# Gate products of the second attention stage on fp16 halves, made by ScalarE and GpSimd

### Which function is being tuned?

```python
Q_char = _linear(char_emb, Wq_c, bq_c); K_sub = _linear(subword_emb, Wk_s, bk_s); V_sub = _linear(subword_emb, Wv_s, bv_s)
scores = jnp.einsum('bqh,bkh->bqk', Q_char, K_sub) * scale
char2sub = jnp.einsum('bqk,bkh->bqh', jax.nn.softmax(scores, axis=-1), V_sub)
...
sub2char = jnp.einsum('bqk,bkh->bqh', jax.nn.softmax(scores2, axis=-1), V_char)
gate_in = jnp.concatenate([char2sub, sub2char], axis=-1)
gate = jax.nn.sigmoid(jnp.einsum('blh,oh->blo', gate_in, Wg) + bg)
return gate * char2sub + (1 - gate) * sub2char
```

### What was edited?

The 512 turned values are now written by ScalarE scaled by 64, and a second activation of ScalarE rounds them to fp16 (high half). GpSimd subtracts the high half from the float32 values and writes the low half in fp16, as one instruction on 128x512 in every turn, between the normalisation steps of block b-2 and the scatters. TensorE's gate waits for the low half and runs 24 fp16 products in place of the 16 float32 instructions. `wg` is split into halves once, by VectorE, in turn 0 after the softmax. The scale is taken out in the tanh and in the residual sum. A semaphore of the first normalisation is merged into another. The diff is whole:

```diff
--- before.py
+++ after.py
@@ -1633,6 +1633,10 @@
             pr = sa("pr", [P, 2, P])
             prT = sa("prT", [P, 2, P])
             both = sa("both", [P, 2, 2, DC, P])
+            late = region(SHARED + WEIGHTS + STAGED, 41 * 1024)
+            both16 = late("c_both16", [P, 2, 2, 2 * DC, P], F16)
+            wg16 = late("c_wg16", [P, 2, 2 * DC, D], F16)
+            b_low = psem("c_blow")
             th = sa("th", [P, 2, DC, P])
             dif = sa("dif", [P, DC, P])
             res = sa("res", [P, DC, P])
@@ -1648,8 +1652,8 @@
             c_const, c_cast = sem("c_const"), psem("c_cast")
             yg_ld, x_ld, ctx_ld = [sem(f"c_gather{i}") for i in range(NY)], [sem(f"c_row{i}") for i in range(6)], load_sems("c_ctx")
             xs_st, scat = load_sems("c_xs_st"), [sem(f"c_scat{i}") for i in range(NS)]
-            x2_steps, x2_ready, n1_stat, n1_rstd, xn_ready, xt_done, xnT_ready = (psem(f"c_{n}") for n in (
-                "x2s", "x2", "n1stat", "n1rstd", "xn", "xt", "xnT"))
+            x2_steps, x2_ready, n1_rstd, xn_ready, xt_done, xnT_ready = (psem(f"c_{n}") for n in (
+                "x2s", "x2", "n1rstd", "xn", "xt", "xnT"))
             ts_done, tc_done, ts_out, tc_out, vs_done, vc_done, vs_ready, vc_ready = (psem(f"c_{n}") for n in (
                 "tsp", "tcp", "tso", "tco", "vsp", "vcp", "vs", "vc"))
             s_done, m_steps, m_ready, e_done, p_steps, p_ready, tp_done, pT_ready = (psem(f"c_{n}") for n in (
@@ -1765,7 +1769,7 @@
                 def norm1(b):
                     if inside(b):
                         p = b % 2
-                        pool.wait_ge(n1_stat, b + 1)
+                        pool.wait_ge(x2_steps, 3 * b + 3)
                         if due(b - 1):
                             pool.wait_ge(xn_ready, b - 1)
                         pool.tensor_scalar(rstd1[:, p, 0:1], mv1[:, p, 1:2], EPS, None, ALU.add).then_inc(n1_rstd, 1)
@@ -1785,6 +1789,14 @@
                         pool.tensor_tensor(rstd2[:, p, 0:1], rstd2[:, p, 0:1], minus_half[:, :], ALU.pow).then_inc(n2_rstd, 1)
                         pool.wait_ge(n2_rstd, b * 3 + 2)
                         pool.tensor_scalar(rstd2[:, p, 1:2], mv2[:, p, 0:1], rstd2[:, p, 0:1], -1.0, ALU.mult, ALU.mult).then_inc(n2_rstd, 1)
+
+                def low_both(b):
+                    if inside(b):
+                        pool.wait_ge(both_ready, 2 * b + 2)
+                        if due(b - 1):
+                            pool.wait_ge(gate_done, b - 1)
+                        pool.tensor_tensor(both16[:, b % 2, 1, :, :].rearrange("p c t -> p (c t)"), both[:, b % 2, :, :, :].rearrange("p d c t -> p (d c t)"),
+                                           both16[:, b % 2, 0, :, :].rearrange("p c t -> p (c t)"), ALU.subtract).then_inc(b_low, 1)
 
                 def scatter(b, k):
                     g, j, n = group_of[b]
@@ -1816,6 +1828,7 @@
                 gather(3)
                 for b in range(NB + 4):
                     norm2(b - 2)
+                    low_both(b - 1)
                     for c in turn.get(b, ()):
                         scatter(*c)
                     norm1(b + 2)
@@ -1886,7 +1899,12 @@
                         act.wait_ge(pv_done, b + 1)
                         if due(b - 1):
                             act.wait_ge(r_ready, b - 1)
-                        act.activation(both[:, b % 2, :, :, :].rearrange("p d c t -> p (d c t)"), psum[:, 5, :], ACT.Copy).then_inc(both_ready, 1)
+                        act.activation(both[:, b % 2, :, :, :].rearrange("p d c t -> p (d c t)"), psum[:, 5, :], ACT.Copy, scale=X_SCALE).then_inc(both_ready, 1)
+                        act.wait_ge(both_ready, 2 * b + 1)
+                        if due(b - 1):
+                            act.wait_ge(gate_done, b - 1)
+                        act.activation(both16[:, b % 2, 0, :, :].rearrange("p c t -> p (c t)"), both[:, b % 2, :, :, :].rearrange("p d c t -> p (d c t)"),
+                                       ACT.Copy).then_inc(both_ready, 1)
 
                 def gate(b):
                     if inside(b):
@@ -1894,7 +1912,8 @@
                         if due(b - 1):
                             act.wait_ge(r_ready, b - 1)
                         for c in range(DC):
-                            i = act.activation(th[:, b % 2, c, :], psum[:, 6, c * P:(c + 1) * P], ACT.Tanh, bias=bg[:, c:c + 1], scale=0.5)
+                            i = act.activation(th[:, b % 2, c, :], psum[:, 6, c * P:(c + 1) * P], ACT.Tanh, bias=bg[:, c:c + 1],
+                                               scale=0.5 / (X_SCALE * W_SCALE))
                         i.then_inc(th_ready, 1)
 
                 def normalise_x3(b):
@@ -2025,7 +2044,7 @@
                         pe.wait_ge(vs_ready, b + 1)
                         pe.wait_ge(vc_ready, b + 1)
                         if due(b):
-                            pe.wait_ge(both_ready, b)
+                            pe.wait_ge(both_ready, 2 * b - 1)
                         for d in range(2):
                             for c in range(DC):
                                 at = (d * DC + c) * P
@@ -2034,13 +2053,16 @@
 
                 def gate(b):
                     if inside(b):
-                        pe.wait_ge(both_ready, b + 1)
+                        pe.wait_ge(b_low, b + 1)
+                        if b == 0:
+                            pe.wait_ge(w_split, 6)
                         if due(b):
                             pe.wait_ge(x3_ready, b)
+                        parts = [(c, px, pw) for c in range(2 * DC) for px, pw in ((0, 0), (0, 1), (1, 0))]
                         for o in range(DC):
-                            for c in range(2 * DC):
-                                i = pe.matmul(psum[:, 6, o * P:(o + 1) * P], wg[:, c, o * P:(o + 1) * P], both[:, b % 2, c // DC, c % DC, :],
-                                              start=(c == 0), stop=(c == 2 * DC - 1))
+                            for k, (c, px, pw) in enumerate(parts):
+                                i = pe.matmul(psum[:, 6, o * P:(o + 1) * P], wg16[:, pw, c, o * P:(o + 1) * P], both16[:, b % 2, px, c, :],
+                                              start=(k == 0), stop=(k == len(parts) - 1))
                         i.then_inc(gate_done, 1)
 
                 def back(b):
@@ -2128,13 +2150,13 @@
                             dve.wait_ge(n1_rstd, 3 * (b - 1))
                         dve.scalar_tensor_tensor(out=ytmp[:, :], in0=yg[:, b % NY, 0, :], scalar=rw[:, 0:1], in1=x,
                                                  op0=ALU.mult, op1=ALU.add).then_inc(x2_steps, 1)
-                        dve.wait_ge(x2_steps, 2 * b + 1)
+                        dve.wait_ge(x2_steps, 3 * b + 1)
                         dve.scalar_tensor_tensor(out=x, in0=yg[:, b % NY, 1, :], scalar=rw[:, 1:2], in1=ytmp[:, :],
                                                  op0=ALU.mult, op1=ALU.add).then_inc(x2_ready, 1)
                         dve.wait_ge(x2_ready, b + 1)
                         dve.bn_stats(st1[:, :], x).then_inc(x2_steps, 1)
-                        dve.wait_ge(x2_steps, 2 * b + 2)
-                        dve.bn_aggr(mv1[:, b % 2, :], st1[:, :]).then_inc(n1_stat, 1)
+                        dve.wait_ge(x2_steps, 3 * b + 2)
+                        dve.bn_aggr(mv1[:, b % 2, :], st1[:, :]).then_inc(x2_steps, 1)
 
                 def softmax(b):
 
@@ -2180,7 +2202,8 @@
                         if due(b - 1):
                             dve.wait_ge(x3_st[p], nth(b - 2))
                             dve.wait_ge(xn2_ready, b - 1)
-                        dve.tensor_tensor(xnew[:, p, :], psum[:, 6, D:2 * D], x6[:, b % 6, :], ALU.add).then_inc(x3_ready, 1)
+                        dve.scalar_tensor_tensor(out=xnew[:, p, :], in0=psum[:, 6, D:2 * D], scalar=1.0 / X_SCALE, in1=x6[:, b % 6, :],
+                                                 op0=ALU.mult, op1=ALU.add).then_inc(x3_ready, 1)
                         dve.wait_ge(x3_ready, b + 1)
                         dve.bn_stats(st2[:, :], xnew[:, p, :]).then_inc(n2_steps, 1)
                         dve.wait_ge(n2_steps, b + 1)
@@ -2219,6 +2242,12 @@
                                              op0=ALU.mult, op1=ALU.subtract).then_inc(w_split, 1)
                     dve.wait_ge(w_split, 3)
                     dve.scalar_tensor_tensor(out=wvl, in0=wvc[:, :, :], scalar=W_SCALE, in1=wvh[:, :, :],
+                                             op0=ALU.mult, op1=ALU.subtract).then_inc(w_split, 1)
+
+                def split_gate():
+                    dve.tensor_scalar(wg16[:, 0, :, :], wg[:, :, :], W_SCALE, None, ALU.mult).then_inc(w_split, 1)
+                    dve.wait_ge(w_split, 5)
+                    dve.scalar_tensor_tensor(out=wg16[:, 1, :, :], in0=wg[:, :, :], scalar=W_SCALE, in1=wg16[:, 0, :, :],
                                              op0=ALU.mult, op1=ALU.subtract).then_inc(w_split, 1)
 
                 def top(b):
```

(2 more changed lines are left out.)

### What did one profiled run look like?

One profiled execution on the slowest core, in us unless ns is written; L12 is line 12 of the kernel. 1 busy time (PEld: TensorE's weight loads), 2 busy tenths in 40 slices (PEclk: granted clock), 3 DMA queues, 4 the chain that ended last, 5 costly groups with the idle time before them and its releaser, 6 DMA issues.

```text
span 1403.4 us, 38441 instructions
## 1 busy us (share of the span) xinstructions
PE 1318.8 (94%) x13285; PEld 1068.0 (76%) x13285; DVE 874.2 (62%) x2398; ACT 832.0 (59%) x1948; POOL 752.0 (54%) x1035
## 2 busy tenths in 40 slices
PE   5999999998799999999998899999976999999997
PEld 4787777776566666666665899999974999999996
DVE  4888888987633233332332688888874666666664
ACT  4788888885355555555552666666643555555543
POOL 6448888886633333333331558888845344444322
PEclk9999999999899999999999999999996999999999
DMA  4345434443299999999995223333313556554541
GB/s 128 98 128 128 122 102 128 113 116 68 55 180 170 199 178 181 172 176 179 169 180 125 82 89 98 99 97 96 91 58 78 149 149 147 148 141 126 142 123 54
DMA packets 299964, 177.61 MB, mean 127 GB/s; under 512 B 232094, under 2 KB 278400, under 8 KB 299780
## 3 DMA queue, kind: packets, MB, share of 16 engines
q1 hardware_dynamic: 278196, 140.44, 45.1%
q0 software_dynamic: 18608, 32.21, 8.6%
q10 hardware_dynamic: 2976, 2.52, 0.7%
HBM read 93.44 MB, written 31.97 MB: 89 GB/s over the span
## 4 chain that ended last, share of the span: by engine, by line
PE 69%; ACT 9%; DVE 6%; DMA 6%; issue 5%; POOL 3%; SPq 2%; ACTq 0%; DVEq 0%; POOLq 0%
PE psum L2500 15%; PE psum L1541 11%; PE psum L1521 11%; PE psum L2517 7%; PE psum L2042 4%; PE psum L2032 2%; DMA b_hT<-b_h 2%; PE psum L1952 2%; PE psum L1958 2%; PE psum L866 2%; ACT qeo L680 1%; PE psum L1991 1%; PE psum L1997 1%; ACT pT L726 1%; POOL dram_ids L1795 1%
## 5 line engine op out<-in xcount | busy, mean ns | idle before, releaser
L2500 PE MATMUL psum<-d_xT,d_w 128*128 128x256 f16 (+1 forms) x2304 | 221.5, 255 | 0.0
L1436 DVE SCALAR_TENSOR_TENSOR b_h<-b_hid,b_h 128x1024 f16<-128x1024 f32 x71 | 87.0, 1225 | 210.6 <-ACT b_h L1471 210.6
L2500 PEld LDWEIGHTS psum<-d_xT,d_w 128*128 128x128 f16 x2304 | 198.5, 98 | 18.8
L1541 PE MATMUL psum<-arena,b_hT 128*128 x1704 | 199.3, 274 | 4.6 <-DMA b_hT<-b_h 4.6
L1521 PE MATMUL psum<-arena,b_xT 128*128 x852 | 195.6, 379 | 3.4 <-DMA b_xT<-b_x 1.5
L1541 PEld LDWEIGHTS psum<-arena,b_hT 128*128 128x128 f16 x1704 | 166.8, 98 | 41.0 <-issue 7.2
L1346 POOL DMA_INDIRECT b_xg<-dram_normed,b_gi x71 | 69.4, 978 | 201.4 <-issue 115.4
L2588 ACT ACTIVATE d_sg<-psum 128x256 f32<-128x256 f32 (+1 forms) x192 | 66.9, 348 | 149.7 <-PE psum L2500 149.7
L1521 PEld LDWEIGHTS psum<-arena,b_xT 128*128 128x128 f16 x852 | 83.4, 98 | 92.3 <-issue 8.5
L2654 DVE SCALAR_TENSOR_TENSOR d_hf<-psum,d_sg 128x256 f32<-128x256 f32 (+1 forms) x192 | 71.6, 379 | 91.7 <-ACT d_sg L2588 84.0
L1464 ACT ACTIVATE b_hid<-psum 128x512 f32<-128x512 f32 x142 | 83.6, 596 | 68.5 <-PE psum L1521 66.2
(11 more groups left out here) (340 smaller groups left out, 3029.1 us busy)
## 6 DMA issues: line engine op xcount, KB each, us to landing
d_wst<-in_L_w SPq DMA_DIRECT2D x64, 384.0 KB
stage<-in_L_w SPq DMA_DIRECT2D x32, 512.0 KB
dram_expert_rows<-b_ys SPq DMA_DIRECT2D x71, 128.0 KB
ctxT<-in_ctxT SPq DMA_DIRECT2D x64, 128.0 KB
dram_normed<-xn SPq DMA_DIRECT2D x64, 128.0 KB
x<-in_x SPq DMA_DIRECT2D x32, 128.0 KB, 4.2
dram_x<-xnew SPq DMA_DIRECT2D x32, 128.0 KB, 5.1
c_x<-dram_x SPq DMA_DIRECT2D x32, 128.0 KB, 3.0
```

The source lines that it names most:

```text
L1436: dve.scalar_tensor_tensor(out=h16[:, p, 1, :], in0=hid[:, p, :], scalar=H_SCALE, in1=h16[:, p, 0, :], op0=ALU.mult, op1=ALU.subtract).the ...
L1541: i = pe.matmul(psum[:, 6 + p, 0:D], hT[:, p, ph_, c, :], weights(e, 2 + c // 4, pw, (c % 4) * D, D), start=(n == 0), stop=(n == len(terms ...
L2500: i = pe.matmul(psum[:, q, m * n:(m + 1) * n], w16[:, fc % RING, pw, col:col + P], xT[:, p, px, c, at:at + n], start=(k == 0), stop=(k == ...
```

### How fast was the old version?

| what | value |
|---|---|
| median of 3 runs | 1402.03 us (1399.7 to 1404.74) |
| the profiled execution's own time | 1405.72 us |
| its span | 1403.4 us |
| PE busy over the span | 1318.8 us (94%) |
| DVE, ACT, POOL busy | 874.2, 832.0, 752.0 us (62%, 59%, 54%) |
| from 850 to 900 us (second attention): PE, DVE, ACT, POOL | 49.09, 43.03, 32.81, 40.59 us of 50 |
| granted TensorE clock from 850 to 900 us | 1.00 |

### What did the forecast say?

GpSimd's lengthened turn was taken to set the second attention's period, swallowing TensorE's saving: 1402 + 30 (scatter turns) + 5 (early turns' loop) + 2 (weight split) = 1439 us, range 1423 to 1453 us.

### Faster or slower?

Slower: a run takes 2.8% more time than it did.

| | before | after |
|---|---|---|
| median | 1402.14 us (10 runs) | 1441.43 us (9 runs, 1438.22 to 1452.97) |
| ratio | 1 | 1.0285, 95% interval 1.0261 to 1.0308 |
| span of the profiled execution | 1403.4 us | 1437.6 us |
| PE busy from 850 to 900 us | 49.09 us | 42.70 us |
| GpSimd, block 0 to block 31 of the second attention | 792.1 to 1054.1 us | 790.5 to 1088.3 us |

The account below looks back on a forecast made before the run.

Parts of the forecast that it names:

- GpSimd's turn becomes longer than TensorE's and sets the period: Second attention: GpSimd's turn, 8.07 us against TensorE's 8.4, becomes about 9.5 us with the subtraction and sets the period.
- The subtraction takes 1.3 to 1.5 us: GpSimd's new low-half instruction on 128x512, estimated from its 0.758 us tensor operation on 128x256, half the columns.
- 30 us come from GpSimd's own work in some 27 turns: Second attention's turns with scatters: GpSimd's longer turn adds 1.1 us in each of about 27 turns.
- The loop takes 9.3 us, 0.9 us more, in the early turns: Five turns without scatters: gate, tanh, mix, transpose back, residual, statistics, normalisation, low half, next gate; 5 us in all.
- TensorE's shorter gate is worth 14 us if only that counted: Second attention's gate: 1.78 us becomes 1.34 us, saving 0.44 us per block over 32 blocks; expected swallowed by TensorE's wait.
- The one free turn of 8.07 us: GpSimd before the change, 834.61 to 842.68 us: a scatter turn without waits for another engine, taken as its own work.
- Splitting the weights costs about 2 us once, and ScalarE's activation fits in idle time: VectorE's one-time split of the gate's weights adds about 2 us; ScalarE's extra 0.6 us activation adds nothing.

### Why was the prediction right, and where its steps missed?

The main cause: the change puts one more subtraction on 128x512 into every turn of GpSimd, and GpSimd had almost no room for it. With the low half taken out of the changed kernel, and all else kept, it took 1402.69 us in place of 1441.43; with the same subtraction made by VectorE it took 1409.32 us, 1.0013 of the kernel before (0.9992 to 1.0035). The larger part of the 39 us is GpSimd's added work, the smaller the gate's wait for it in a bad place: over the kernel without a low half, 25 us with the low half made but not waited for (1427.63 us), and 11 us with the wait alone, on an instruction of 0.19 us (1413.46 us). The last 3 us come only with both together.

- *GpSimd's turn becomes longer than TensorE's and sets the period.* Right. The shorter turns of GpSimd, without a wait for another engine inside, took 9.15 to 9.18 us after the change, against 8.07 to 8.41 us before; 9.5 us was said. TensorE stood 44.2 us ahead of the gate.
- *The subtraction takes 1.3 to 1.5 us, estimated as near twice 0.758 us on 128x256.* Too high: the median is 1.149 us. The same instruction on 2 columns took 0.190 us, so a part of its time does not grow with the columns; but twice 0.758 us less that part would still be 1.33 us, an estimate, and why the row on 128x256 takes so long stays open. The Trainium skill, in "GPSIMD Engine Reference", section 3.1, gives about 2.6 cycles per element for a two-input operation; 512 of them at the 1.2 GHz that it uses would be 1.11 us, an estimate from that page, and this case's trace agrees with 1.149 us.
- *30 us come from GpSimd's own work in some 27 turns.* Near in its sum, wrong in its cause. Turns 6 to 31, from the first scatter on, grew by 31.8 us, but by 20.2 us only in the kernel whose gate does not wait for the low half. The other 11.6 us are the gate's wait, which the prediction counted for the early turns only: 3.7 us in turns 6 to 26, and 8.0 us in the last five, where up to four scatters stand together. Moving the low half ahead of the normalisation steps cut the 31 turns from 297.8 to 282.7 us, and the kernel to 1428.31 us.
- *TensorE's clock* stands nowhere in the prediction. After the change it fell to half (a granted clock of 0.50) four times before the stage ended. TensorE was busy 14.2 us in these stretches, so up to 7 us of the loss can have come this way, an estimate, against less than 1 us before the change. In the kernel whose gate did not wait for the low half it fell in the last turn only. No run separates the clock from the waits.
- *The loop takes 9.3 us, 0.9 us more, in the early turns.* Near: 9.02 us, 0.73 more. It can be summed from the runs: 8.14 us with the low half shrunk to 0.19 us, and 0.96 us for the rest of it makes 9.10. The five early turns together grew by 4.0 us; 5 was said. Here the low half's length costs time only because the gate waits for it: made and not waited for, it left the period at 7.79 us.
- *TensorE's shorter gate is worth 14 us if only that counted.* The size per block was right: in the first three turns the period fell from 8.28 to 7.84 us with no low half made, the 0.44 us that were said. The step failed in taking TensorE as the only limit of the turns with scatters. GpSimd's own work there is 8.35 us, so without any low half they went from 8.46 to 8.38 us on average only, and the kernel to 0.9973 of before. With two small instructions per turn taken off GpSimd besides (the additions of the epsilon in both normalisations), the kernel took 1395.24 us (0.9898 of before). The one free turn of 8.07 us that the prediction took for GpSimd's work was the shortest kind: its small steps were quicker there (0.57 us for the power against 0.78). Before the change GpSimd waited for VectorE in every fourth of these turns only, some 0.75 us, and in the others for nobody. Rows of the kernel before:

```profile
834.93 0.57 POOL L1785 TENSOR_TENSOR rstd<-rstd,minus_half 128x1 f32<-128x1 f32 x1
843.00 0.78 POOL L1785 TENSOR_TENSOR rstd<-rstd,minus_half 128x1 f32<-128x1 f32 x1
...
868.40 0.24 POOL L1783 TENSOR_SCALAR rstd<-mv 128x1 f32<-128x1 f32 x1 [0.74 <-DVE mv L2189]
```

- *Splitting the weights costs about 2 us once, and ScalarE's activation fits in idle time.* The split's two instructions took 0.69 and 1.23 us, as the rows of VectorE after the change show. From VectorE's first sum of expert rows to the first step of the second normalisation the kernel took 23.7 us before and 25.4 us after, which fits; no run leaves the split out. The activation took 0.63 us per block, and the kernel that kept it and left out the low half lost nothing against the kernel before.

```profile
774.68 0.69 DVE L2248 TENSOR_SCALAR c_wg<-c_wg 128x1024 f16<-128x1024 f32 x1
775.40 1.23 DVE L2250 SCALAR_TENSOR_TENSOR c_wg<-c_wg,c_wg 128x1024 f16<-128x1024 f32 x1
```

That the time came out 2 us beside the forecast is partly luck: the subtraction was put too long, and the wait's share, with the clock behind it, too small.

### What carries over to other kernels?

In a pipeline of several engines, sum each engine's whole turn, issue gaps included, in the stage where the change acts. GpSimd's busy share before the change was 81% (40.59 of 50 us) and yet its turn was nearly full: four indirect DMA issues of about 1 us with gaps of up to 0.3 us, and six small steps that depend on each other. Work that is moved to "another engine" costs nearly its full length once that engine's turn equals the period (here 1.0 us per turn for 1.15 us of work), and a saving on the busiest engine is worth nothing beyond the next turn in length. And a value that gates the busiest engine belongs ahead of the steps that depend on a longer loop: making the low half ahead of the normalisation steps gave back 13 us.

### What did the runs show of the hardware?

GpSimd's subtraction stopped VectorE. The second of VectorE's two additions of expert rows takes 0.485 us in every block before, and a median of 1.448 us after (1.26 us or more in 22 of 32 blocks). In order of time, kernel after:

```profile
847.55 1.49 DVE L2154 SCALAR_TENSOR_TENSOR c_x<-c_yg,routew,c_ytmp 128x256 f32<-128x256 f32 x1
847.61 1.15 POOL L1798 TENSOR_TENSOR c_both<-c_both,c_both 128x512 f16<-128x512 f32 x1
```

The same two instructions by source line, first VectorE's in the kernel before, then in the one after:

```profile
L2132 DVE SCALAR_TENSOR_TENSOR c_x<-c_yg,routew,c_ytmp x32: 483/485/487, 768.5 to 1021.8; 128x256 f32<-128x256 f32 x32
```

```profile
L2154 DVE SCALAR_TENSOR_TENSOR c_x<-c_yg,routew,c_ytmp x32: 485/1448/1492, 765.1 to 1048.2; 128x256 f32<-128x256 f32 x32
```

It starts 0.06 us before GpSimd's instruction by the records and ends 0.28 us after it: 1.0 us of waiting inside an instruction, which counts as busy. That its record starts first did not spare it. With the low half made earlier in the turn, the subtraction met a tiny VectorE instruction on 128x2 instead, and that took 1.25 us in place of 0.16. The Trainium skill, in "SBUF — State Buffer", section "Who interferes with whom", says that VectorE and GpSimd share a pair of ports as an exclusive lock, so that one of them stands while the other's instruction runs; the trace agrees, for VectorE's instructions with two inputs from SBUF (0.485 to 1.49 us). Its statistics instruction, with one input, kept its 0.43 us beside a running subtraction, in the kernel where the low half was made and not waited for:

```profile
903.06 0.43 DVE L2158 BATCH_NORM_STATS2 st<-c_x 128x6 f32<-128x256 f32 x1
903.12 1.16 POOL L1798 TENSOR_TENSOR c_both<-c_both,c_both 128x512 f16<-128x512 f32 x1
```

The hold is real but is not what made most of the loss: that last kernel had it on the sum of expert rows in 6 of 32 blocks and still took 1427.63 us. What it adds to the rest is not separated by a run. The other way round, GpSimd's power on 128x1 took 0.57 us in some turns and 0.77 in others, and 1.01 us in most turns with scatters of the kernel with VectorE making the low half, where it starts 0.11 us behind VectorE's subtraction:

```profile
893.29 1.01 POOL L1789 TENSOR_TENSOR rstd<-rstd,minus_half 128x1 f32<-128x1 f32 x1
```

So a part of what moving the work to VectorE saves seems to come back: its turns with scatters took 8.60 us on average, against 8.38 without a low half, and GpSimd waited for nobody in three of four of them.
